# A perceiver block: the remaining value tiles requested ahead of the next x and the next keys

### Which function is being tuned?

```python
def reference(x, ctx_1024, ...):          # x (16, 64, 512), ctx_1024 (16, 1601, 512)
    x = x + _L0_xattn_ref(_layernorm(x), ctx_1024, ctx_1024, 16, Wq, bq, Wk, bk, Wv, bv)
    x = x + _L0_attn_ref(_layernorm(x), ...)   # 16 heads, rotary, causal
    x = x + _L0_ffn_ref(_layernorm(x), ...)    # bitlinear, gelu, bitlinear
    return x
# _L0_xattn_ref
q, k, v = Q @ Wq.T + bq, K @ Wk.T + bk, V @ Wv.T + bv
weights = softmax(q @ k.T / sqrt(512))
out = weights @ v
```

### Which lines change?

In each iteration from 1 on, SyncE issues the loads of value tiles 6 to 12 of this iteration before the load of the next x and of the next pair's key chunks 0 and 1, and no longer after them. No other engine's program differs.

```diff
@@ -261,11 +261,11 @@
                 load_keys(i, 3)
                 if i == 1:
                     load_vals(1, 0, VSLOTS)
+                load_vals(i, VSLOTS, NT)
                 if i + 1 < NP:
                     load_x(i + 1)
                     load_keys(i + 1, 0)
                     load_keys(i + 1, 1)
-                load_vals(i, VSLOTS, NT)
                 if j is not None:
                     sp.wait_ge(sem("res"), j + 1)
                     sp.dma_start(out_pairs[j], x2s[j % NX][:, :]).then_inc(sem(f"stored{j % NX}"), 16)
```

### What did one profiled run look like?

The page is one execution under the profiler, slowest core; times in us unless marked ns, Lnnn a source line. Parts: engine busy times, 40 slices in busy tenths (PEclk is TensorE's granted clock), DMA queues, the critical chain, the costliest instruction groups (busy, mean ns, idle before and its releaser), DMA issues.

```text
span 578.0 us, 8754 instructions
## 1 busy us (share of the span) xinstructions
PE 540.8 (94%) x3476; PEld 277.3 (48%) x3476; DVE 349.9 (61%) x710; ACT 174.4 (30%) x430; POOL 42.1 (7%) x49
## 2 busy tenths in 40 slices
PE   6999899928999999999999999999999999899886
PEld 2775254504545364536444644554453545255653
DVE  5248843892677447942795268726774478356874
ACT  0142133231125313441145113431154034411541
POOL 0000100020110002000210011001100110010010
PEclk9999989977999999999999999999999999999898
DMA  8999999379456846675656745783578360600000
GB/s 305 421 413 410 357 418 327 144 284 392 147 197 245 296 162 245 229 246 229 228 196 234 292 144 188 257 328 100 188 260 312 122 225 1 238 1 18 3 2 36
DMA packets 30473, 127.70 MB, mean 221 GB/s; under 512 B 3928, under 2 KB 4312, under 8 KB 28768
## 3 DMA queue, kind: packets, MB, share of 16 engines
q1 hardware_dynamic: 28992, 125.91, 58.9%
q10 hardware_dynamic: 1440, 1.22, 0.6%
HBM read 125.02 MB, written 2.10 MB: 220 GB/s over the span
## 4 chain that ended last, share of the span: by engine, by line
PE 71%; DMA 11%; DVE 10%; issue 5%; ACT 1%; POOL 1%; SPq 0%; DVEq 0%; POOLq 0%
PE psum L342 28%; PE psum L373 11%; DMA val_ring<-in_vals 10%; PE psum L386 10%; PE psum L337 5%; PE psum L467 4%; DVE small L1014 3%; PE psum L543 3%; PE psum L519 2%; PE psum L393 2%; DVE f_arena L979 2%; DVE f_arena L980 2%; PE psum L503 2%; PE psum L478 1%; PE psum L488 1%
## 5 line engine op out<-in xcount | busy, mean ns | idle before, releaser
L386 PE MATMUL psum<-val_ring,p_t 128*64 128x512 f32 (+1 forms) x416 | 101.4, 621 | 19.5 <-DMA val_ring<-in_vals 19.3
L373 PE MATMUL psum<-key_ring,qk_t 128*64 128x400 f32 (+1 forms) x512 | 92.6, 505 | 0.0
L386 PEld LDWEIGHTS psum<-val_ring,p_t 128*64 128x64 f32 (+1 forms) x416 | 26.8, 139 | 83.7 <-issue 42.1
L373 PEld LDWEIGHTS psum<-key_ring,qk_t 128*64 128x64 f32 x512 | 34.1, 136 | 50.3 <-issue 48.8
L342 PE MATMUL psum<-wlat_t,x1n_t 128*128 128x512 f32 x128 | 57.9, 597 | 0.1
L342 PE MATMUL psum<-w_raw,f_arena 128*128 128x512 fp8e4 x240 | 54.3, 379 | 0.6 <-DVE f_arena L1000 0.6
L295 POOL TENSOR_TENSOR small<-small 128x1 f32<-128x1 f32 x24 | 19.1, 796 | 395.8 <-DVE small L940 395.8
L811 ACT ACTIVATE arena_a<-arena_a,small 128x64 f32<-128x64 f32 x112 | 37.2, 333 | 35.3 <-DVE small L1079 35.3
L342 PEld LDWEIGHTS psum<-w_raw,f_arena 128*128 128x128 bf16 x240 | 22.9, 98 | 34.2 <-issue 9.4
L342 PEld LDWEIGHTS psum<-wlat_t,x1n_t 128*128 128x128 f32 x128 | 23.6, 190 | 25.2 <-issue 24.3
L753 ACT ACTIVATE x1n_t<-psum 128x512 f32<-128x512 f32 x15 | 9.0, 597 | 79.6 <-PE psum L337 79.6
(11 more groups left out here) (186 smaller groups left out, 726.4 us busy)
## 6 DMA issues: line engine op xcount, KB each, us to landing
val_ring<-in_vals SPq DMA_DIRECT2D x96, 512.0 KB
key_ring<-in_keys SPq DMA_DIRECT2D x48, 800.0 KB, 6.8
key_ring<-in_keys SPq DMA_DIRECT2D x16, 802.0 KB, 6.3
f_arena<-in_w SPq DMA_DIRECT2D x4, 1024.0 KB, 16.1
val_ring<-in_vals SPq DMA_DIRECT2D x8, 260.0 KB
f_arena<-in_fold SPq DMA_DIRECT2D x4, 512.0 KB, 5.4
x_in<-in_x SPq DMA_DIRECT2D x8, 256.0 KB, 2.7
w_raw<-in_w SPq DMA_DIRECT2D x2, 1024.0 KB, 19.8
```

Source lines behind the costliest of these rows:

```text
L373: mm = nc.tensor.matmul(bank[b * T:(b + 1) * T, 0:KEYS[c]], qk_t[:, 2 * h + kk, b * T:(b + 1) * T], key_unit(c, h)[:, kk, b, :], start=(h ...
L386: mm = nc.tensor.matmul(banks[0][b * T:(b + 1) * T, :], p_t[0:r, t, b * T:(b + 1) * T], val_ring[0:r, n % VSLOTS, b, :], start=(t == 0), s ...
```

### What were the times without the change?

| quantity | before |
|---|---|
| median of 3 runs (lowest to highest) | 573.98 us (571.93 to 577.08) |
| the profiled execution's own time | 579.83 us |
| its span | 578.0 us |
| TensorE matmul busy | 540.8 us, 94% |
| VectorE busy | 349.9 us, 61% |
| ScalarE busy | 174.4 us, 30% |
| share of the chain that ended last: TensorE, DMA, VectorE | 71%, 11%, 10% |
| idle time of VectorE before y_n (8 times) | 37.7 us |
| HBM traffic | 125.02 MB read, 2.10 MB written |

### Faster or slower?

The edit cost 4.5% of the run time.

| quantity | before | after |
|---|---|---|
| median (lowest to highest), 4 runs each | 574.36 us (571.93 to 577.08) | 600.58 us (597.19 to 602.98) |
| ratio after to before, 95% interval | | 1.0451 (1.0382 to 1.052) |
| the profiled execution's own time | 579.83 us | 597.19 us |
| its span | 578.0 us | 595.3 us |
| VectorE idle before y_n | 37.7 us, 8 times | 5.4 us, 2 times |

The change made the kernel 26.2 us slower by the medians. The two profiled executions differ by less, 17.3 us of span. That of before was above all four of its timed runs: in it the last 16 products of the feed-forward took 5.28 us, against 3.61 us after, and the granted clock averaged 0.87 from 565 to 578 us. That of after was the fastest of its four runs. So the traces are used for where the time went, the medians for how much.

What follows compares the result with a forecast made beforehand. The prediction took TensorE to set the pace where the change acts, starved in iteration 1 and delayed through VectorE's order in iterations 2 to 6: 574.0 - 8.7 + 19.5 = 584.8 us, predicted as 585 us, range 577 to 596.

Steps and rivals of the forecast that it cites:

- In iterations 2 to 6 the value requests gain nothing: Iterations 2 to 6: seven value requests, spread over 10.18 us, each already wait for a product, so moving them forward brings nothing.
- x lands 4.7 us after its issue at 257.1, near 261.8: Iterations 2 to 6: the next x goes out after the last value request and takes 4.7 us, like the result's store.
- The rival: Iterations 2 to 6: x lands at 259.8, costing 1.8 us an iteration; time 574.3 us; chance of within 1%: 0.16.
- 3.9 us an iteration from VectorE's order: Iterations 2 to 6: x's norm precedes add, attention normalisation and y_n, so TensorE's turn of y slips 3.9 us, 19.5 in all.
- The clock may drop, at 2 us an iteration: Slow side: added gaps may drop the granted clock, as in iteration 1; 2 us more an iteration gives 595 us.
- Iteration 1 gains 8.7 us: Iteration 1: earlier value tiles end VectorE's 9.92 us wait; 9.9 minus 1.2 gives 8.7 us, x about 1 us late.

### Why was the prediction wrong?

The forecast was 585 us, with a range of 577 to 596 us, and the changed kernel took 600.58 us.

**The cause.** The change makes the kernel slower because x, a transfer of 256 KB, is asked for last. With x alone moved behind the value tiles, the kernel took 598.19 us, against 573.58 us before and 600.58 us with the whole change; with the keys alone moved behind them and x left ahead, it took 567.93 us. In iterations 2 to 6 VectorE then waits some 10 us for x, in iteration 1 5.09 us (56.3 us in all, 0.0 us before), with the work that TensorE needs behind it in program order. TensorE stands idle meanwhile, and its clock falls after that. With the norm of x moved behind the attention weights in VectorE's order, and the loads as changed, the kernel took 584.53 us.

**"In iterations 2 to 6 the value requests gain nothing": right.** The first of them went out at 246.83 us after and 246.84 us before. Each waits for the value product six tiles back, so standing earlier in SyncE's order is no use.

**"x lands 4.7 us after its issue at 257.1, near 261.8": right.** It was issued at 257.12 and VectorE took it up at 261.66 us. The price was read from the store of the result, issued at the very same place in the queue. The rival, a landing in 2.7 us and with it no change of the time, did not come true. x took 2.6 us in the median where it was asked for ahead of the value tiles (the run with the keys alone moved) and 4.6 us behind them in the changed kernel. The Trainium skill, "DMA: Bandwidth & Descriptors", section "Two DMAs through the same engine are not ordered", says that descriptors of one queue of a DMA engine start in order; these two medians are in keeping with it, though they don't show single descriptors.

**"3.9 us an iteration from VectorE's order": nearly right.** With TensorE's gaps filled by unused products, so that the clock stayed up, the iterations took 64.4 us, against 61.1 us before: 3.3 us, 16.3 us for five against the 19.5 put down. The forecast let TensorE transpose y, the scaled result of the value products, at 267.6 us in iteration 3, instead of 263.7. Before, it began with y 0.88 us after it had begun with the attention weights (263.77 and 262.89 us); after the change it took up the weights at 266.26 us. An estimate from these rows, 266.26 plus 0.88, puts y at 267.14 us at the full clock, 3.4 us later than before, and that is nearly all of the difference from 3.9.

**"The clock may drop, at 2 us an iteration", kept out of the sum: this is the step that failed.** It was not a chance but the ordinary case. TensorE now stood idle twice in each iteration, for 2.39 and 1.45 us with 0.63 us of work between in iteration 3, and the granted clock fell to its lower level (1.2 of 2.4 GHz) in each of the five iterations; for the same 405 products and transposes the engine was busy 61.8 to 63.5 us instead of 60.5. Before, its gap at this place was 0.45 us in iteration 3, and all five iterations ran at 1.00. With the gaps filled the kernel took 585.95 us: 14.6 us less than the changed kernel by the medians, though TensorE had more to do, and 9.4 us less in iterations 2 to 6 by the traces. So the price of 2 us an iteration was about right (1.9 us by the traces); what failed is that the sum put it at nothing. The run with the gaps filled landed within 1 us of the 585 us forecast, which had been worked out at full clock, but in part by luck: 3.2 us too much for VectorE's order, 5.1 us too much gained in iteration 1 (below) and a start from 574.0 us where the kernel before took 573.15 us beside this run nearly cancel. The Trainium skill, "TensorE: Matmul & The Clock Gate", section "What's actually happening", puts it so: "the default state is throttled, and activity releases the throttle." The trace agrees, in iteration 3 of the changed kernel, with 1.00 through the gaps (262 to 266 us), 0.56 and 0.58 in the next two stretches of 2 us, and 1.00 again from 270 us on, after TensorE had been at work without a break.

**"Iteration 1 gains 8.7 us": right in kind, 2.4 times too large.** With the new order in iteration 1 alone the kernel gained 3.6 us (569.96 against 573.58 us). The forecast let x land 1 us late for VectorE. VectorE took it up 8.5 us after its issue and waited 5.09 us. With the keys alone moved, and x asked for ahead of the value tiles, VectorE waited for nothing of it, and by the traces iteration 1 took 60.4 us, against 68.4 us before and 65.2 us after the change: 8.0 us gained instead of 3.2. So the value tiles were worth about what had been forecast, and the late x took most of it back. The tiles did get forward, but one behind the other: from 112 to 126 us the DMA engines moved 298 to 411 GB/s and TensorE still waited for six tiles in turn, with x behind them. In iteration 3 the rate was 125 GB/s in the 2 us before x was issued, and it was in such a quieter queue that the 4.7 us had been read. The 3.2 MB of keys that follow x are not the difference: they followed as closely in iteration 3, and with them ahead of the value tiles instead, x still took 7.9 us in iteration 1.

**The sum.** By the traces x cost 16.3 us and the clock 9.4 us in iterations 2 to 6; less the 3.6 us that iteration 1 gave by the medians, that makes 22.1 us of the 26.2 us measured. With 14.6 us for the clock it makes 27.3 us, but that figure and the 26.2 us share one median, so the closer agreement proves little. The two profiled executions differ by 17.3 us: 25.7 us more in iterations 2 to 6, 3.2 us less in iteration 1, and 5.2 us less ahead of iteration 1 and behind iteration 6, where the change moves nothing and executions differ by themselves. The fastest of the changed kernel's four runs had a mean clock of 0.974, the others 0.968 to 0.972.

### What carries over to other kernels?

In a queue that waits in order, a request put forward gains only if it isn't held by its own wait, and whatever it passes inherits that wait: look first whether the moved load stood ready, then for what the passed ones are needed. A small load that an in-order engine takes up ahead of other work deserves the early place; the large ones that are needed late can go behind (putting only the key chunks behind gave 1.1%). And a new gap on a TensorE that ran without one can cost twice: its own length, and the products behind it at the lower clock. Here the first was 16.3 us over five iterations and the second 9.4 us by the traces, 14.6 us by the medians.

### What did the runs show of the hardware that had not been expected?

- Short gaps were enough for the granted clock to fall: 1.77 to 2.39 us and then 1.15 to 1.45 us, with a few transposes between, in each of five iterations. With one such gap instead of two, it fell after 1.76, 1.86, 2.35 and 2.73 us and stayed up after one of 1.85 us, so the length alone didn't decide it. In iteration 3 of the changed kernel the lower level lasted some 4 us; over five iterations it cost 9.4 us in the traces (331.24 against 321.81 us).
- Unused products in a gap pay only if they end before it does. With 14 and 10 of them (3.39 and 2.40 us) the kernel took 598.26 us, with 7 and 5 (1.83 and 1.28 us) 585.95 us, at a granted clock of 1.00 in iterations 2 to 6 of both.
- The same 256 KB transfer took 2.6 us in the median where it was asked for ahead of the value tiles, and in the changed kernel 3.9 to 4.8 us behind the last tiles of iterations 2 to 6 and 8.5 us behind the run of tiles in iteration 1. Large transfers followed it closely in all six cases, so what stood ahead of it is what differs.
